# Causal mask products of a decoder layer: 64x64 quarters in place of the full array

## The edit

The identity's product is cut in two by query halves. A map's mask takes its 64 contracted rows from the half of the partitions in which the map's queries and keys lie (`mine`), and each half of the queries is an output of 64 partitions, so that a product fills a 64x64 quarter of the array. The first 64 queries get all 128 columns of both diagonal blocks; the last 64 get only columns 64 to 127, since columns 0 to 63 are never masked for them. The order of the maps puts one from each half of the partitions in turn, so that four neighbouring products have four different quarters. The triangle table repeats after 64 partitions. A nop of TensorE that takes the wait for `head_done` stands ahead of the first product.

```diff
             def scores(pairs):
 
                 maps = [(j, q) for j, h in pairs for q in (2 * h, 2 * h + 1)]
-                for _, q in maps:
-                    diagonal = psum[:, q, 0:4 * P].rearrange("p (a b) -> p a b", a=2)[:, :, 0:P]
-                    nc.tensor.matmul(diagonal, ident_b[:, :], tri_b[:, :, :], start=True, stop=False, skip_group_check=True)
+                for q in (q for n in range(2) for _, q in maps[n::2]):
+                    mine = slice(q // 2 * HD, q // 2 * HD + HD)
+                    for to in range(2):
+                        above = psum[to * HD:to * HD + HD, q, 0:4 * P].rearrange("p (a b) -> p a b", a=2)[:, :, to * HD:P]
+                        nc.tensor.matmul(above, ident_b[mine, mine], tri_b[mine, :, 0:P - to * HD], start=True, stop=False,
+                                         skip_group_check=True)
                 for t in range(TT):
...
             def visit(s):
                 if s2:
                     pe.wait_ge(head_done[0], r * UNITS + (s + 1))
+                    alone(pe)
                     scores([(s, 1), (s + 1, 0)] if s + 1 < UNITS else [(s, 1)])
...
                 if s2:
                     pe.wait_ge(head_done[0], r * UNITS + UNITS)
+                    alone(pe)
                 scores([(0, 0)])
...
-    tri = np.where(np.arange(P)[None, :] > np.arange(P)[:, None], MASKED, 0.0)
+    tri = np.where(np.arange(P)[None, :] > np.arange(P)[:, None] % HD, MASKED, 0.0)
     tabs[:, TRI:TRI + 2 * P] = np.tile(tri, (1, 2))
```

## The program it belongs to

```python
mask = jnp.triu(jnp.full((T, T), -jnp.inf, dtype=x.dtype), k=1)[None, None]
scale = 1.0 / math.sqrt(DH)
s1 = jnp.einsum('bhtd,bhsd->bhts', q1, k1) * scale + mask
s2 = jnp.einsum('bhtd,bhsd->bhts', q2, k2) * scale + mask
a1 = jax.nn.softmax(s1, axis=-1)
a2 = jax.nn.softmax(s2, axis=-1)
diff = a1 - lam * a2
out = jnp.einsum('bhts,bhsd->bhtd', diff, v)
```

## Where the time went without the edit

| | before |
|---|---|
| time, median of 3 runs | 1886.22 us (1878.35 to 1887.61) |
| profiled execution, its own time | 1883.48 us |
| its span in the trace | 1881.7 us |
| TensorE busy | 1725.4 us (92%), 8898 matmuls |
| VectorE busy | 1320.9 us (70%) |
| ScalarE busy | 828.8 us (44%) |
| GpSimd busy | 705.2 us (37%) |
| granted TensorE clock, mean | 0.965 |

### Profiler output for the unedited kernel

The page is one execution under the profiler, slowest core; times in us unless marked ns, Lnnn a source line. Parts: engine busy times, 40 slices in busy tenths (PEclk is TensorE's granted clock), DMA queues, the critical chain, the costliest instruction groups (busy, mean ns, idle before and its releaser), DMA issues. The chain is left out here.

```text
span 1881.7 us, 29740 instructions
## 1 busy us (share of the span) xinstructions
PE 1725.4 (92%) x8898; PEld 909.1 (48%) x8898; DVE 1320.9 (70%) x3721; ACT 828.8 (44%) x2962; POOL 705.2 (37%) x903
## 2 busy tenths in 40 slices
PE   6799999999999999999999999999999785688886
PEld 2355555554545555555555555555555443222222
DVE  3576777787878787878787877778787745644443
ACT  0464545454545454545454545555554611121221
POOL 2344443434343434343444444443343310232332
PEclk9899999999999999999999999999999897799898
DMA  5000000000001010101010101010104052699983
GB/s 198 23 1 12 34 25 34 24 33 24 34 23 39 18 44 13 46 11 46 11 46 11 46 11 46 11 46 0 46 0 189 10 235 87 211 369 355 356 279 45
DMA packets 36515, 145.46 MB, mean 77 GB/s; under 512 B 3120, under 2 KB 3376, under 8 KB 32112
## 3 DMA queue, kind: packets, MB, share of 16 engines
q1 hardware_dynamic: 29296, 127.01, 17.5%
q0 software_dynamic: 7168, 17.83, 4.4%
HBM read 118.08 MB, written 26.76 MB: 77 GB/s over the span
## 5 line engine op out<-in xcount | busy, mean ns | idle before, releaser
L408 POOL TENSOR_SCALAR ex<-ex,rden 128x128 f32<-128x128 f32 (+1 forms) x512 | 403.6, 804 | 536.8 <-DVE cmul L683 536.8
L466 ACT ACTIVATE ex<-psum,low 128x128 f32<-128x128 f32 (+1 forms) x1024 | 417.0, 422 | 405.9 <-DVE low L674 405.7
L928 PE MATMUL psum<-wqkv_sb,xnT 128*128 128x512 f32 x768 | 357.9, 610 | 6.4 <-DVE rope L665 5.6
L674 DVE TENSOR_REDUCE low<-psum 128x2 f32<-128x256 f32 (+1 forms) x512 | 259.2, 547 | 60.3 <-PE psum L958 60.3
L928 PE MATMUL psum<-wo_sb,oT 128*128 128x512 f32 x512 | 226.7, 596 | 3.6 <-DVE oT L819 3.4
L928 PEld LDWEIGHTS psum<-wqkv_sb,xnT 128*128 128x128 f32 x768 | 141.1, 193 | 162.2 <-issue 162.2
L692 DVE SCALAR_TENSOR_TENSOR diff<-ex,cmul 128x128 f32<-128x128 f32 (+1 forms) x512 | 189.2, 430 | 42.7 <-POOL ex L408 42.6
L466 ACT ACTIVATION_READ_ACCUMULATOR ex<-psum,low 128x1 f32 x1024 | 211.4, 206 | 0.0
L387 POOL TENSOR_SCALAR ve<-mv 128x1 f32<-128x1 f32 x96 | 21.8, 227 | 377.0 <-DVE mv L639 376.8
L474 ACT COPY diffT<-psum 128x384 f32<-128x384 f32 x256 | 111.2, 494 | 91.4 <-PE psum L938 90.7
L928 PEld LDWEIGHTS psum<-wo_sb,oT 128*128 128x128 f32 x512 | 95.5, 191 | 113.2 <-issue 109.0
(11 more groups left out here) (170 smaller groups left out, 2446.6 us busy)
## 6 DMA issues: line engine op xcount, KB each, us to landing
w_slot<-wexp SPq DMA_DIRECT2D x32, 2304.0 KB, 11.7
table<-row SPq DMA_DIRECT2D x16, 576.0 KB, 2.8
xt<-x SPq DMA_DIRECT2D x16, 512.0 KB, 3.2
ct<-ctx SPq DMA_DIRECT2D x16, 512.0 KB, 3.2
x<-x SPq DMA_DIRECT2D x16, 512.0 KB, 3.2
out<-x SPq DMA_DIRECT2D x16, 512.0 KB, 2.7
wqkv_sb<-wqkv SPq DMA_DIRECT2D x3, 1024.0 KB, 8.3
wo_sb<-wo SPq DMA_DIRECT2D x1, 2048.0 KB, 14.6
```

The lines of the kernel that those rows point to most:

```text
L408: ins = nc.gpsimd.tensor_scalar(ex[:, j % 2, 2 * h, s], ex[:, j % 2, 2 * h, s], rden[:, j % 2, k:k + 1], None, ALU.mult)
L466: ins = nc.scalar.activation(ex[:, j % 2, q, s], psum[:, q, s], ACT.Exp, bias=low[:, j % 2, k:k + 1], scale=-1.0, accum_out=den[:, j % 2, ...
L674: ins = vec.tensor_reduce(low[:, j % 2, at:at + 2], psum[:, 2 * h:2 * h + 2, t * P:P + 2 * t * P], AX.X, ALU.min)
L928: return nc.tensor.matmul(out_, lhsT, rhs, start=start, stop=stop)
```

## Measured

The kernel now needs 0.58% less time.

The changed kernel takes 1874.13 us (median of 7 runs, 1862.84 to 1876.35), the kernel before 1884.12 us beside it (7 runs). The ratio is 0.9942, 95% interval 0.9927 to 0.9958: about 11 us, 0.6%, faster (the two medians differ by 10 us). The span in the trace goes from 1881.7 to 1872.2 us.

What follows compares the result with a forecast made beforehand. TensorE was taken to bound the kernel; 22 us saved by the masks in 112 full visits, less some 4 us given back, made 1886 - 18 = 1868 us, 8 times in 10 between 1852 and 1884 us.

Steps and rivals of the forecast that it cites:

- TensorE sets the pace, so what it saves shortens the span: Where the mask acts, TensorE is busy 197.7 of each 200 us, so its savings shorten the span nearly in full.
- The masks would take 0.33 us: Mask products of a full visit: estimated 0.33 us for 0.53, saving 0.20 us in each of 112 visits, 22 us.
- two rounds (0.21 to 0.26 us): Masks of a full visit, if the quarters share the array: two rounds of four quarters need 0.21 to 0.26 us.
- eight products issued one by one (0.43 us): Masks of a full visit at the scores' step of 0.054 us per product: eight small products take up to 0.43 us.
- Of the 22 us that the masks save, only nops and short calls would give back, some 4 us: The 32 calls with two maps save nothing; they and 144 nops may give back some 4 us of 22.
- The way to slower, quarters one after another: Full-visit masks take 0.80 us for 0.53, short calls half more: +30 and +4 us, 1920 us; chance of slower 0.12.

## Looking back

### Why the prediction was right in direction and too large in size

**The kernel got faster because the masks of a full visit take two rounds of four quarters, 0.34 us, where they took four full products, 0.53 us; it gained only about 11 us because the change of the array's form, from full products to quarters, starts the masks 0.09 us later in each of these visits.** A full visit masks four maps; a sequence has seven, and two calls with two maps. That the mask step shrank is shown by the trace; that the change of form and not the added nop costs the 0.09 us is shown by two runs: with the nop alone added to the kernel before, the time did not move (ratio 0.9997, 0.9987 to 1.0007) and the step from eight 512-column products to the masks stayed 3.44 us; without the nop in six of the seven full visits the changed kernel's step stayed 3.53 us in all but one of them, where the moved wait made it longer.

*TensorE sets the pace, so what it saves shortens the span: right.* It is busy for 197.9 of each 200 us after the change and for 197.7 before. In one loop turn of 93.53 us, seven full visits change by -0.19 us in the masks and +0.09 us ahead of them, about -0.69 us in all. The two calls with two maps take 0.08 and 0.12 us longer, but TensorE waits for VectorE soon behind each (in brackets the idle time and what ended it), in the kernel before

```profile
762.10 0.87 PE L938 MATMUL psum<-tab,diff 128*128 128x128 f32 x6 [0.24 <-DVE diff L692]
774.33 0.39 PE L928 MATMUL psum<-gmv,tab 128*128 128x8 f32 x2 [0.62 <-DVE gmv L905]
```

and after

```profile
757.36 0.87 PE L938 MATMUL psum<-tab,diff 128*128 128x128 f32 x6 [0.16 <-DVE diff L692]
769.60 0.39 PE L928 MATMUL psum<-gmv,tab 128*128 128x8 f32 x2 [0.51 <-DVE gmv L905]
```

and these waits get shorter by 0.08 and 0.11 us. The sum is -0.68 us, the period fell by 0.67.

*The masks would take 0.33 us: right in number, 0.34, and by luck.* The 0.33 us was an estimate between two rounds (0.21 to 0.26 us) and eight products issued one by one (0.43 us). Measured, two rounds of 256 columns are 0.21 us, at 0.107 us each (half the 0.43 us of a 512-column product); about 0.1 us beyond that is the change to the form of the scores, which the prediction did not have, and the kernel before pays it too (0.53 us for four products of 0.107, which the prediction read as 0.13 us each). Eight products are not too many to issue: the first four start within 0.01 us, and the four of the second two-map call take 0.33 us as well. With 256 columns in all eight products the time of a visit's masks stayed at 0.34 us, so the 64 columns per block that are left out play no part: they run beside a longer product. The interleaved order hardly does either: with the maps in their own order the masks took 0.35 us.

*Of the 22 us that the masks save, only nops and short calls would give back, some 4 us: the step that failed.* The sum counted a visit's masks from their start to the scores and put the start itself, behind full products, at nothing. It came 0.09 us later in 112 full visits: 10 us of the 21 us that the shorter masks save (112 times 0.19), which leaves the 11 us measured. The 4 us came to nothing. The nop moves no step where its wait has been met, and what the short calls lose TensorE waits less behind them. The price stood in the trace of the kernel before, where value products on half the columns are followed by eight full ones:

```profile
717.34 3.60 PE L928 MATMUL psum<-wqkv_sb,xnT 128*128 128x512 f32 x8
720.78 0.60 PE L954 MATMUL psum<-tri_b,ident_b 128*128 128x256 bf16 x4
721.31 0.94 PE L958 MATMUL psum<-kT,qT 32*128 32x128 f32 x16
722.18 0.87 PE L978 MATMUL psum<-diffT,v 128*64 128x256 f32 x8
722.98 3.70 PE L928 MATMUL psum<-wqkv_sb,xnT 128*128 128x512 f32 x8
726.52 0.82 PE L938 MATMUL psum<-tab,diff 128*128 128x128 f32 x6
```

Eight 512-column products step 3.44 us behind full products (717.34 to 720.78) and 3.54 us right behind the half-column ones (722.98 to 726.52): 0.10 us for a change of form. The changed kernel has one such change at the start of every call. Its second two-map call, whose wait has long been met, shows what that does where nothing is saved:

```profile
764.67 0.82 PE L938 MATMUL psum<-tab,diff 128*128 128x128 f32 x6
765.42 0.40 PE L956 MATMUL psum<-tri_b,ident_b 64*64 64x256 bf16 x4
765.75 0.92 PE L961 MATMUL psum<-kT,qT 32*128 32x128 f32 x8
```

and in the kernel before:

```profile
769.41 0.82 PE L938 MATMUL psum<-tab,diff 128*128 128x128 f32 x6
770.06 0.38 PE L954 MATMUL psum<-tri_b,ident_b 128*128 128x256 bf16 x2
770.37 0.92 PE L958 MATMUL psum<-kT,qT 32*128 32x128 f32 x8
```

The masks start 0.75 us after the group ahead, for 0.65, and take 0.33 us, for 0.31. In the first two-map call they start 0.96 us after it, for 0.86, but there TensorE waits for the exponentials, and the nop alone, with full masks, gives the same 0.96 us.

The Trainium skill, "TensorEngine Tiling (Array Packing)", under Tiling Modes, Key Properties, says that a change of the tiling mode drains TensorE, while a move to another tile of the same mode does not. The traces agree that a change costs, 0.09 to 0.10 us, and that a move to another quarter does not: the four quarters start within 0.01 us. With masks in the form of the scores (32 rows each, which leaves out three quarters of each mask) the masks took 0.12 us for one round, next to nothing beyond the 0.107 us of its columns, and the kernel 1842.66 us.

*The way to slower, quarters one after another: did not happen.* Eight products of 256 columns in a row at 0.107 us would be 0.86 us; in the run with all columns they took 0.34.

What stays open is what the array does in the 0.09 us. The weight load of a full mask product starts 0.43 us before its matmul, behind the product ahead (720.35 for 720.78), and that of the first quarter only with it (716.52 for 716.53); such a load takes about 0.1 us. The nop does not make the load late: with it alone, the load of a full mask still starts 0.43 us ahead. Whether the drain or the late load is the cost was not told apart.

### What to carry to other kernels

Count the changes of the array's form (full, halves, quarters, row groups) before splitting small products: here each cost 0.1 us, so a split pays where several rounds are saved behind one change, and lost 0.12 us in a call that saves none (here a wait behind that call got shorter by as much). Put small products in the form of their neighbours where the data allow it. Read such costs from start to start, since the modelled ends of the product ahead cover the gap and the profile shows no idle time.

### What the hardware showed that was not expected

- A nop with a wait that is already met costs TensorE nothing that can be measured: with 144 nops alone the time moved by a ratio of 0.9997 (0.9987 to 1.0007). Where the wait is not yet met, the product behind the nop starts later than one that carries the wait itself: 0.14 us after the exponential for 0.06, in the first two-map call.
- The order of products over the quarters hardly matters: with neighbouring maps on the same two quarters, eight products took 0.35 us for 0.34. Products start ahead of earlier ones whose quarter is still taken. In the changed kernel each map's 256-column product stands ahead of its 128-column one; yet the two 128-column products of the second round start 0.08 to 0.09 us behind the first product and the two 256-column ones 0.13 to 0.14 us behind it (medians; the order is the same in all 112 full visits).
- With masks in the scores' own form the sixteen score products step 0.76 us, for 0.87 behind masks of another form. So a change may cost more than the 0.1 us ahead of the scores. The starts show where: from the first round of four scores to the second it is 0.11 us there and 0.21 us in the changed kernel, while the rounds behind step alike. Why is not shown.
